# Scatters grouped by four superchunks, broadcasts issued ahead of waiting loads, one of five one-hot parts over an even number of tiles

### What does this kernel compute?

```python
h = jnp.maximum(_layernorm(x, axis=-1), 0.0)
# inside the layer:
h = feat @ W_node.T
rf = review_feat @ W_review.T
m = (h[src_idx] + rf) * edge_w
rst = jax.ops.segment_sum(m, dst_idx, num_segments=N_NODES)
# and then
x = x + rst
```

### What does the change do?

Instead of one scatter at each of four places of a round, two pairs are scattered together behind the first pick (pairs 2 and 3 of the round before) and two behind the fourth (pairs 0 and 1). The sync queue's program goes by pairs: two broadcasts, then staged source indices, then the two superchunks' attribute loads. Of the five one-hot parts the first covers 16 tiles and not 17; the seventeenth is a zeroed filler tile. In the last round the fourth superchunk is picked and not fetched, its second set of one-hots is made whole, and the scatters, the first projection and the sums stand in another order.

```diff
--- before.py
+++ after.py
@@ -25,11 +25,12 @@
 EPS = 1e-5
 MATMUL, ROWS = "matmul", "rows"
 KINDS = [MATMUL, MATMUL, MATMUL, ROWS, MATMUL, MATMUL, MATMUL, ROWS]
-LAST_KINDS = [MATMUL, MATMUL, MATMUL, ROWS, ROWS]
+LAST_KINDS = [MATMUL, MATMUL, MATMUL, MATMUL, ROWS]
 PAIRS = len(KINDS) // 2
 SETS = 2
 PER = PAIRS // SETS
 ODD = 2 * TILES + 1
+SWIFT = 1
 WARM_UP = 30
 BANKS = 4
 BANK = 512
@@ -304,20 +305,22 @@
             sp.dma_start(by_node(h_dram)[X_SPLIT:LO_ROWS], h_rows[X_SPLIT:LO_ROWS]).then_inc(h_stored, 16)
 
             def prefetch(i, kinds):
-                for j, kind in enumerate(kinds):
-                    first_round = isinstance(i, int) and i == 0
-                    s = i * len(KINDS) + j
-                    q, r = kinds[:j].count(MATMUL), kinds[:j].count(ROWS)
-
-                    if kind == ROWS and not (first_round and r == 0):
-                        wait(sp, rows_fetched[r], i * (16 * TILES))
-                        stage_src(s, r)
-                    if kind == MATMUL and not (first_round and q < 2):
-                        wait(sp, onehot_ready[q // 2], i)
-                        spread(s, q)
-                    if not (first_round and j < 2):
-                        wait(sp, scattered[j // 2], i)
-                        load_attr(sp, j, edge_start(s), attr_loaded[j])
+                first_round = isinstance(i, int) and i == 0
+                for j in range(0, len(kinds), 2):
+                    here = range(j, min(j + 2, len(kinds)))
+                    for q in range(j, min(j + 2, kinds.count(MATMUL))):
+                        if not (first_round and q < 2):
+                            wait(sp, onehot_ready[q // 2], i)
+                            spread(i * len(KINDS) + [k for k, kind in enumerate(kinds) if kind == MATMUL][q], q)
+                    for k in here:
+                        r = kinds[:k].count(ROWS)
+                        if kinds[k] == ROWS and not (first_round and r == 0):
+                            wait(sp, rows_fetched[r], i * (16 * TILES))
+                            stage_src(i * len(KINDS) + k, r)
+                    for k in here:
+                        if not (first_round and k < 2):
+                            wait(sp, scattered[k // 2], i)
+                            load_attr(sp, k, edge_start(i * len(KINDS) + k), attr_loaded[k])
 
             rounds(sp, prefetch)
 
@@ -444,11 +447,11 @@
             act.wait_ge(place_turns, 1)
             nc.scalar.copy(place_t[:, :], place_turned).then_inc(place_ready, 1)
 
-            def relu(i, q, c):
-
-                wait(act, scattered[mm_slots[q] // 2], i)
+            def relu(i, j, q, c):
+
+                wait(act, scattered[j // 2], i)
                 act.wait_ge(picked_ready[q], i * HALVES + (c + 1))
-                nc.scalar.activation(V[:, mm_slots[q], c * GRP:(c + 1) * GRP, F:WIDE], picked(q, c), ACT.Relu,
+                nc.scalar.activation(V[:, j, c * GRP:(c + 1) * GRP, F:WIDE], picked(q, c), ACT.Relu,
                                      scale=1.0 / SCALE).then_inc(relu_done[q], 1)
 
             def weigh(i, j, c):
@@ -467,7 +470,7 @@
                     for c in range(HALVES):
                         weigh(i, j, c)
                         if kind == MATMUL:
-                            relu(i, kinds[:j].count(MATMUL), c)
+                            relu(i, j, kinds[:j].count(MATMUL), c)
 
             rounds(act, evict)
 
@@ -533,12 +536,13 @@
             dve.wait_ge(wcat_turns, 1)
             nc.vector.tensor_copy(w_cat_t[:, :], wcat_turned).then_inc(wcat_ready, 1)
 
-            def make_one_hots(i, d, n=2, tiles=ODD):
-                for q in range(2 * d, 2 * d + n):
+            def make_one_hots(i, d, swift=SWIFT):
+                for q in range(2 * d, 2 * d + 2):
                     dve.wait_ge(lo_loaded[q], (i + 1) * 32)
-                for q in range(2 * d, 2 * d + n):
+                for q in range(2 * d, 2 * d + 2):
                     wait(dve, picked_ready[q], i * HALVES)
                 for k in range(PARTS):
+                    tiles = 2 * TILES if k < swift else ODD
                     last = nc.vector.tensor_scalar(one_hot[:, d, 0:tiles, k, :], lo_bc[:, d, 0:tiles, :], lo_id[:, k:k + 1],
                                                    None, ALU.is_equal)
                 last.then_inc(onehot_ready[d], 1)
@@ -584,7 +588,7 @@
 
             def make(i, kinds):
                 if isinstance(i, int) and i == 0:
-                    make_one_hots(i, 0, 2, 2 * TILES)
+                    make_one_hots(i, 0, PARTS)
                     dve.wait_ge(near_table_ready, HALVES)
                     dve.wait_ge(repeats_cleared, 1)
                     dve.wait_ge(place_ready, 1)
@@ -609,16 +613,16 @@
                 make_one_hots(i, 0)
                 find_hits(i, 0, 2)
                 find_hits(i, 1, 2)
-                make_one_hots(i, 1, 1, TILES + 1)
+                make_one_hots(i, 1)
                 gather_set(i - 1, 1)
                 add_acc(i - 1, 0, (i - 2, 1))
                 find_hits(i, 2, 1)
                 add_acc(i - 1, 1, (i - 1, 0))
+                gather_odd(i, 1)
                 gather_set(i, 0)
                 dve.wait_ge(amiss_summed, 1)
                 nc.vector.tensor_reduce(outside[:, :], amiss_sum, AX.X, ALU.max).then_inc(flag_ready, 1)
                 add_acc(i, 0, (i - 1, 1))
-                gather_odd(i, 1)
                 add_acc(i, 1, (i, 0), 1)
 
             def find_amiss():
@@ -769,9 +773,11 @@
                     if kind == MATMUL:
                         pick(i, kinds[:j].count(MATMUL))
                     if j == 0 and not first_round:
-                        scatter(i - 1, PAIRS - 1)
-                    if j > 0 and j % 2 == 0 and kind == MATMUL:
-                        scatter(i, j // 2 - 1)
+                        scatter(i - 1, 2)
+                        scatter(i - 1, 3)
+                    if j == 4 and kind == MATMUL:
+                        scatter(i, 0)
+                        scatter(i, 1)
                     if j == 2 and not first_round:
                         sum_set(i - 1, 1)
                     if j == 6:
@@ -789,15 +795,15 @@
             def last_products(i, kinds):
 
                 products(i, kinds)
-                pe.wait_ge(relu_done[1], (i + 1) * HALVES)
+                scatter(i, 2, kinds)
+                scatter(i, 0, kinds)
+                scatter(i, 1, kinds)
                 pe.wait_ge(amiss_step, 7)
                 nc.tensor.matmul(amiss_sum, ones[0:NS, :], amiss[:, 4, :], start=True, stop=True).then_inc(amiss_summed, 1)
                 project(0, 0, 64)
                 project(0, 64, 96).then_inc(projected, 1)
-                scatter(i, 1, kinds)
+                sum_set(i, 1, 1, P // 2)
                 sum_set(i, 0)
-                scatter(i, 2, kinds)
-                sum_set(i, 1, 1, P // 2)
                 pe.wait_ge(acc_added[1], adds(i, 1))
                 project(1, *RUNS[1]).then_inc(projected, 1)
 
```

### What did one profiled run look like?

One profiled execution on the slowest core, in us unless ns is written; L12 is line 12 of the kernel. 1 busy time (PEld: TensorE's weight loads), 2 busy tenths in 40 slices (PEclk: granted clock), 3 DMA queues, 4 the chain that ended last, 5 costly groups with the idle time before them and its releaser, 6 DMA issues.

```text
span 369.1 us, 19541 instructions
## 1 busy us (share of the span) xinstructions
PE 320.7 (87%) x7926; PEld 300.2 (81%) x7926; DVE 295.8 (80%) x429; ACT 272.6 (74%) x974; POOL 207.4 (56%) x227
## 2 busy tenths in 40 slices
PE   1728969988988989989899999899998998999984
PEld 1728969977988988979889889788897897898973
DVE  3657899778889899899898997998988989987011
ACT  4916775986887888878778978798788788778700
POOL 8026537645646756576567376664764674656720
PEclk9987998999999999999999999999999999999955
DMA  5458476678577775876786778667867767582001
GB/s 156 121 155 186 103 174 131 130 158 161 121 160 162 140 158 131 168 165 125 168 164 129 170 136 166 154 131 162 169 131 157 158 136 165 128 172 38 10 3 29
DMA packets 128469, 50.56 MB, mean 137 GB/s; under 512 B 114739, under 2 KB 118442, under 8 KB 128446
## 3 DMA queue, kind: packets, MB, share of 16 engines
q1 hardware_dynamic: 121636, 48.32, 51.6%
q0 software_dynamic: 6656, 1.72, 12.3%
q10 hardware_dynamic: 154, 0.20, 0.2%
HBM read 49.29 MB, written 0.81 MB: 136 GB/s over the span
## 4 chain that ended last, share of the span: by engine, by line
PE 55%; DMA 15%; SPq 14%; DVE 9%; issue 5%; ACT 1%; ACTq 0%; DVEq 0%
PE picked L719 19%; PE picked L720 18%; DMA lo_bc<-lo_b_dram 14%; PE near L742 12%; SPq L232 10%; DVE one_hot L542 7%; PE picked L785 3%; SPq L288 3%; PE acc L752 2%; SPq L290 1%; DMA xs<-in_x_dram 1%; ACT lo_b L427 1%; DVE one_hot L494 0%; SPq L277 0%; DVE xc L491 0%
## 5 line engine op out<-in xcount | busy, mean ns | idle before, releaser
L386 POOL DMA_INDIRECT V<-h_dram,src_now x208 | 199.8, 961 | 144.9 <-issue 77.0
L542 DVE TENSOR_SCALAR one_hot<-lo_bc,lo_id 128x2176 f16<-128x2176 f16 (+2 forms) x190 | 236.2, 1308 | 26.2 <-DMA lo_bc<-lo_b_dram 17.6
L719 PE MATMUL picked<-h_hi,one_hot 128*128 128x80 f16 x3000 | 226.9, 203 | 31.9 <-DVE one_hot L542 31.9
L719 PEld LDWEIGHTS picked<-h_hi,one_hot 128*128 128x128 f16 x3000 | 219.7, 101 | 41.4 <-issue 39.3
L720 PE MATMUL picked<-h_lo,one_hot 128*128 128x80 f16 x3000 | 226.8, 203 | 0.0
L461 ACT ACTIVATE S<-hit,w_now 128x32 f32<-128x32 f16 x808 | 212.0, 341 | 17.7 <-DVE hit L552 17.7
L720 PEld LDWEIGHTS picked<-h_lo,one_hot 128*128 128x128 f16 x3000 | 220.4, 101 | 0.0
L451 ACT ACTIVATE V<-picked 128x320 f32<-128x320 f32 x150 | 65.3, 435 | 52.4 <-PE picked L720 47.7
L742 PE MATMUL near<-V,S 128*32 128x144 f32 (+1 forms) x1616 | 61.8, 293 | 0.0
L742 PEld LDWEIGHTS near<-V,S 128*32 128x32 f32 x1616 | 46.6, 111 | 3.4 <-issue 0.2
L564 DVE COPY local<-near 128x128 f32<-128x128 f32 x25 | 7.2, 287 | 20.5 <-PE near L742 20.5
(11 more groups left out here) (75 smaller groups left out, 57.0 us busy)
## 6 DMA issues: line engine op xcount, KB each, us to landing
V<-in_edge_attr_dram SPq DMA_DIRECT2D x202, 128.0 KB
lo_bc<-lo_b_dram SPq DMA_DIRECT2D x75, 250.0 KB
V<-h_dram,src_now POOLq DMA_INDIRECT x208
lo_bc<-lo_b_dram SPq DMA_DIRECT2D x75, 6.0 KB
src_now<-src_t SPq DMA_DIRECT2D x26, 4.0 KB, 4.4
src_row<-in_src_dram SPq DMA_DIRECT2D x1, 400.0 KB
dst_row<-in_dst_dram SPq DMA_DIRECT2D x1, 400.0 KB
w_row<-in_edge_weight_dram SPq DMA_DIRECT2D x1, 400.0 KB
```

The costliest lines, as they stand in the source:

```text
L386: pool.indirect_dma_start(V[:, j, t, F:G], None, h_dram, bass.IndirectOffsetOnAxis(src_now[:, r, t:t + 1], 0)).then_inc(rows_fetched[r], 16)
L542: last = nc.vector.tensor_scalar(one_hot[:, d, 0:tiles, k, :], lo_bc[:, d, 0:tiles, :], lo_id[:, k:k + 1], None, ALU.is_equal)
L719: nc.tensor.matmul(picked(q, c)[:, g, :], edges, h_hi[:, k, :], start=(k == 0), stop=False)
```

### How fast was the old version?

| What | Value |
|---|---|
| Profiled execution | 370.85 us, span 369.1 us, mean granted clock 0.959 |
| Busy over the span | TensorE 87%, VectorE 80%, ScalarE 74%, GpSimd 56% |
| Stretch 166.18 to 191.25 us (one round) | TensorE busy 23.31 of 25.07 us, VectorE 22.66, ScalarE 20.41, GpSimd 15.49, granted clock 1.00, 152 GB/s |
| One set of five one-hot parts, 128x2176 | 6.36 us |
| Gathering a set on VectorE (L564, L565, L567, means) | 287 + 314 + 379 ns |
| Last round: first projection, L785, from 345.39 us | 9.23 us; GpSimd's last fetch starts at 352.08 us |

### What happened to the run time?

The changed kernel took 395.46 us (median of 4 runs, 390.82 to 398.81) against 374.62 us before (its median with a fourth run added), a ratio of 1.06 with a 95% interval of 1.0402 to 1.0799. It is slower; the profiled execution had a span of 393.2 us against 369.1. Each trace shows one execution, and in three experiments it was one of the slower ones (379.95 us of a median of 374.75 with the new queue order alone, 393.27 of 390.09 with the first two broadcasts ahead, 376.34 of 374.45 with all small transfers ahead), so their waits are, if anything, on the high side.

What follows compares the result with a forecast made beforehand. It took steady rounds as bound by TensorE and VectorE holding each other in turn: 17 us gained in 12 rounds, cut by a third to 12; 376 - 12 - 1 = 363 us, range 353 to 375.

Steps and rivals of the forecast that it cites:

- the loop I added up: Steady round from scatter 1 through gather, first one-hots and TensorE's work: 23.6 us, so 1.4 us less a round.
- frees a broadcast from waiting loads: Sync queue in steady rounds: a broadcast no longer stands behind loads that wait for a scatter; no separate size.
- The term for late loads and rows: Steady rounds: bursts of loads, broadcasts and staging make fetched rows barely timely; a third off 17 us, leaving 12.
- The way to the other side: Late attribute loads and fetches make each round wait 1.5 us for rows, staying at 25 us; with the tail, 379 us.
- The gain on VectorE: One-hots in each round: about 540 ns off each of three sets, 1.6 us of VectorE a round.
- The last round: One more pick (2.9 us) replaces eight fetches, projection (9.2 us) follows the scatters: 0 to 3 us lost.

Runs made afterwards that it cites:

- the kernel with four superchunks loaded in one go: Changed kernel with all broadcasts and staged source indices issued ahead of each group of four attribute loads; 374.45 us, ratio 0.995.

### Why was the prediction wrong?

I had forecast 363 us with a range of 353 to 375, and faster with a chance of 0.70. The changed kernel took 395.46 us and is slower by 6%.

**The main cause is the grouped scatters together with one in-order queue.** Two scatters now stand behind the first pick. Attribute loads 4 to 7 wait for them, and in the sync queue the broadcasts for the next round's first two picks stand behind those loads. That closes a loop: first one-hots (5.9 us), first pick with its handing over (4.7), scatter 2 (1.1), four superchunks of loads and the broadcasts issued (8.9 us, to 181.58), landing (7.1, to 188.69), next first one-hots. From 161.02 to 188.69 that is 27.7 us. The rounds took 27.6 us up to 226 us, 25.7 behind it and 26.93 on average, against 25.26 before. Three runs bear it out. Grouping the scatters alone, with all else as before, took 421.25 us against 372.89; there the same kind of loop ran through the sixth pick's broadcast, 28.6 us a round. The changed kernel with nothing but the broadcasts and source indices moved ahead of the waiting loads took 374.45, so the order of the queue decided 21 of its 22 us. And with only the next round's first two broadcasts moved ahead, TensorE's wait for one-hots fell from 16.1 to 4.6 us in 200 us, though only 5 us of time came back (390.09 us), and TensorE's wait for fetched rows rose from 5.3 to 13.6.

**The step that failed: the loop I added up.** I had said that the change frees a broadcast from waiting loads, and had added up a loop through the engines alone: scatter 1, gather, first one-hots, four picks, four scatters, a sum, 23.6 us in all. It assumes that the broadcast has landed when the gather is done, at 158.79. VectorE waited for it until 161.02. The loop through the queue was left out. What I had not read is that the first two broadcasts of a round still stand behind the last four loads of the round before, whose wait had just been moved. The reader could have seen it in the diff: the queue's loop begins with broadcasts 0 and 1, and what precedes them in the previous pass is the loads of superchunks 6 and 7.

**The loss is larger than the wait.** In the round from 155.74 to 182.87 TensorE was idle for 2.99 of 27.13 us, against 1.76 of 25.07 before: 1.2 us. The other 0.8 are busy time, 24.14 against 23.31, for the pick behind the idle 3 us ran into half the clock: 4.53 us in place of 3.04 (the rest of the round's busy time was 0.7 us shorter). The granted clock fell from 1.00 to 0.50 inside the pick; before, a pick behind 0.82 us of idle time (165.36 to 166.18) ran at 1.00. The Trainium skill, in "TensorE: Matmul & The Clock Gate", section "HAM oscillation — how this bites in real kernels", tells of such a pattern: a wait for a DMA in each pass, after which the next block of matmuls starts at the lower clock. The trace agrees in part: up to 226 us each first pick behind such a wait ran in part at half clock (4.53 against 3.04 us in this round), but this one started at 1.00 and fell inside, and in the later rounds, with at most 1.94 us of idle time before it, the pick ran at 1.00.

**The term for late loads and rows** (a third taken off, 5 us) looked at the right thing, the bunched loads, but was too small, and it named the fetched rows and not the broadcast. The indices' wait rose from 30.8 us (longest 4.3) to 41.6 (longest 7.4) in 200 us, and TensorE waited 5.3 us for rows. The way to the other side that I had named, 379 us with each round at 25, used this wait alone.

**The gain on VectorE was right.** I had counted 0.54 us for each of three sets of one-hots; the parts measured 761 against 1335 ns. Put alone into the kernel before, it took 366.54 us, ratio 0.9842 (0.9783 to 0.99). In the changed kernel it is spent: VectorE's busy time in a round fell from 22.66 to 21.12 us, while its idle time grew from 2.4 to 6.0. The Trainium skill, in "VectorE: DVE Perf Modes", section "What auto-detection actually checks", asks for the fastest mode, beside 16-bit data in SBUF, that the outermost dimensions of source and destination are both even or equal. For the 16-tile form the trace agrees, with 761 against 1335 ns. Read plainly, 17 against 17 tiles would be equal and as fast, and there the trace does not agree; why, no run here shows.

**The new queue order was worth nothing by itself**, ratio 1.002 (0.9973 to 1.0068), where I had counted on it. It cut TensorE's wait for one-hots from 14.8 to 4.9 us in 200 us and, in the one execution traced, bought about an equal one, 11.6 us for fetched rows, since the source indices then landed 6.0 us after their issue in place of 4.4.

**The last round cost 6.2 us, not 0 to 3.** TensorE waited for the fetched rows with nothing left to do, and the projection, which had run beside the fetches, came behind it. The kernel after, from 365 us on:

```profile
366.54 0.94 POOL L389 DMA_INDIRECT V<-h_dram,src_now  x1 [0.30 <-issue]
...
369.55 4.37 PE L746 MATMUL near<-V,S 128*32 128x80 f32 x80 [2.73 <-DMA V<-h_dram,src_now]
...
373.85 9.42 PE L791 MATMUL picked<-w_cat_t,agg 80*64 80x16 f32 x100
...
383.19 1.62 PE L756 MATMUL acc<-spread_to,local 64*80 64x111 f32 x6
```

One wait of 2.73 us, five superchunks' scatters at a mean clock of 0.61, and 9.4 us of projection with no fetch behind it. I had set the saved gathers against it, which are short. With the old last round put back, the stretch from its first pick to the end was 36.4 us in place of 41.6.

**What stays open.** With all small transfers ahead, TensorE still waits 16.8 us in 200 us for fetched rows, and the kernel is 8 us slower than the one with the 16-tile part alone (374.45 against 366.54). Whether these rows start late, because grouping frees their buffers late, or land late in the bursts of loads, was not taken apart. Open too is why the changed kernel left its slow pattern at about 226 us: the next long idle time, 3.19 us of waiting for fetched rows (238.43 to 241.62), was not followed by half clock.

### What carries over to other kernels?

Where work is moved that frees a buffer, look in every in-order queue at what stands behind the load that waits for that buffer, in the next pass of the loop too; add up the loop through the queue and not only the one through the engines. Small transfers that many wait for (indices, broadcasts) go ahead of big ones that may block. When one wait is cured, read which comes next before counting the gain: here moving the first two broadcasts brought 5 us, and moving the others and the indices too brought 21.

### What did the runs show of the hardware?

- The length of an idle time did not by itself decide what the granted clock did. Behind 2.98 us without a matmul (164.10 to 167.08, the kernel after) it fell from 1.00 to 0.50 within the next pick, and behind 2.18 us (166.85 to 169.03, with the first broadcasts moved ahead) it fell to 0.50 too, to a mean of 0.59 over the 3 us that followed. Behind 3.19 us (238.43 to 241.62, the kernel after) it stayed at 1.00:

```profile
238.43:241.62 3.19, 0.00 (x1) 1.00 0.68 166
241.62:244.62 3.00, 3.00 (x85) 1.00 0.92 156
```

- The same instruction over 16 tiles took 757 to 761 ns and over 17 tiles 1335, so leaving out 6% of the elements takes 43% off the time. GpSimd's indirect DMAs took 996 ns (16-tile part alone) and 1008 ns (the kernel after) on average in place of 961. The rise lies in those that ran at the same time as a 16-tile part: with it alone, 22 such took 1167 ns on average and the other 110 took 962.
- With all loads in bunches the sync queue's own issue slows down: an attribute load's issue takes 0.54 us as a rule, eight took 5.5 us in the kernel after (from 172.98 and 176.61), and 10.65 us in the kernel with four superchunks loaded in one go (162.22 to 172.87), where the longest single one took 3.6 us.
